# Graph layer: slots begin when the edges are sorted, with the last six basis tiles between them

**Profile.** How to read it: one execution, slowest core, us unless ns; L and a number is a source line. 1 busy time by engine, 2 the same in 40 slices (tenths; PEclk the granted TensorE clock), 3 DMA queues, 4 the chain that set the end, 5 groups by cost and what they waited for, 6 DMA issues and landing times.

```text
span 635.3 us, 6678 instructions
## 1 busy us (share of the span) xinstructions
PE 540.2 (85%) x2018; PEld 249.3 (39%) x2023; DVE 304.6 (48%) x760; ACT 210.0 (33%) x464; POOL 251.6 (40%) x211
## 2 busy tenths in 40 slices
PE   3657988895666699999988888969999999999996
PEld 0112322221210375555544333528844444444442
DVE  7982862005600188898996876355033201330033
ACT  0223111000000698778725876425210120001200
POOL 9377777777562699999940000000000000000000
PEclk9767999999778699999997999998999999999999
DMA  8995999999699900000000301971000000000001
GB/s 315 403 416 210 407 403 384 388 390 400 251 412 418 343 2 2 1 1 2 1 2 0 133 1 60 259 228 50 1 0 1 0 0 1 1 0 1 0 17 50
DMA packets 25586, 94.50 MB, mean 149 GB/s; under 512 B 4176, under 2 KB 6608, under 8 KB 18768
## 3 DMA queue, kind: packets, MB, share of 16 engines
q1 hardware_dynamic: 20880, 89.63, 37.2%
q0 software_dynamic: 4384, 4.43, 2.0%
q10 hardware_dynamic: 288, 0.03, 0.0%
HBM read 84.41 MB, written 9.67 MB: 148 GB/s over the span
## 4 chain that ended last, share of the span: by engine, by line
PE 67%; DMA 14%; DVE 9%; ACT 5%; issue 3%; another core or an unknown queue 1%; SPq 0%; DVEq 0%; ACTq 0%
PE ps L928 32%; PE ps L1039 16%; DMA ring<-whole 9%; PE ps L950 6%; DMA ring<-left 5%; PE ps L1127 4%; PE ps L1084 2%; PE ps L1049 2%; DVE dense L810 2%; PE ps L1072 1%; DVE dense L777 1%; DVE dense L662 1%; DVE neg_max L824 1%; ACT pool_mem L567 1%; PE ps L923 1%
## 5 line engine op out<-in xcount | busy, mean ns | idle before, releaser
L446 POOL DMA_INDIRECT edge_rows<-pool_mem x128 | 123.9, 968 | 53.6 <-issue 45.0
L810 DVE TENSOR_TENSOR dense<-ps,dense 128x160 f32 x384 | 103.1, 320 | 58.3 <-PE ps L1039 56.9
L950 PE MATMUL ps<-ring,wrows 128*32 128x512 f32 x576 | 92.5, 702 | 34.7 <-DMA ring<-whole 31.4
L1039 PE MATMUL ps<-ring,pool_mem 128*128 128x320 f32 x384 | 113.9, 450 | 6.1 <-ACT pool_mem L546 3.9
L292 POOL TENSOR_TENSOR ring<-pool_mem 128x1280 f32<-128x1280 f32 x48 | 110.8, 2335 | 17.7 <-PE ps L950 16.0
L1039 PEld LDWEIGHTS ps<-ring,pool_mem 128*128 128x128 f32 x384 | 67.7, 192 | 52.7 <-DVE dense L810 28.1
L928 PE MATMUL ps<-dense,qk 128*128 128x512 f32 x192 | 83.1, 592 | 0.0
L537 ACT ACTIVATE ring<-iota_f,pool_mem 128x128 f32<-128x128 f32 x192 | 61.2, 390 | 1.6
L950 PEld LDWEIGHTS ps<-ring,wrows 128*32 128x32 f32 x576 | 18.3, 118 | 98.9 <-DMA ring<-whole 38.1
L928 PEld LDWEIGHTS ps<-dense,qk 128*128 128x128 f32 x192 | 36.2, 190 | 44.0 <-issue 44.0
L928 PE MATMUL ps<-dense 128*128 128x512 f32 x96 | 46.6, 630 | 4.6 <-ACT dense L484 4.6
(11 more groups left out here) (145 smaller groups left out, 522.7 us busy)
## 6 DMA issues: line engine op xcount, KB each, us to landing
ring<-whole SPq DMA_DIRECT2D x48, 1024.0 KB, 9.0
ring<-left SPq DMA_DIRECT2D x16, 768.0 KB, 8.3
w_rows<-wrows SPq DMA_DIRECT2D x16, 256.0 KB, 8.1
dense<-w_rows SPq DMA_DIRECT2D x16, 256.0 KB
edge_rows<-dense POOLq DMA_DIRECT2D x2, 1296.0 KB, 10.4
pool_mem<-edge_rows SPq DMA_DIRECT2D x1, 2160.0 KB, 12.4
edge_rows<-pool_mem POOLq DMA_INDIRECT x128
dense<-w SPq DMA_DIRECT2D x4, 512.0 KB, 5.3
```

The costliest lines, as they stand in the source:

```text
L446: pool.indirect_dma_start(out=edge_rows, out_offset=bass.IndirectOffsetOnAxis(ap=edge_idx[:, j:j + 1], axis=0), in_=fields[:, j, :], in_of ...
L810: dve.tensor_tensor(to, got[:, own], to, ALU.add).then_inc(added, 1)
L950: last = mm(ps[32 * q:32 * q + 32, 4 + bank, :], att_blk[:, layer, v].rearrange("p t i -> p (t i)"), ring[:, k, block * C:(block + 1) * C] ...
L1039: mm(ps[:, s % SLOT_BANKS, 0:SLOT_W], targets[:, turn, :], rhs[:, turn, :], start=True, stop=True).then_inc(slot_mm, 1)
```

**Old kernel.**

| What | us |
| --- | --- |
| median of 3 runs (635.42 to 637.33) | 636.21 |
| the profiled execution's own time | 637.04 |
| its span in the profile | 635.3 |
| TensorE busy / its weight loads | 540.2 / 249.3 |
| VectorE busy | 304.6 |
| GpSimd busy | 251.6 |
| ScalarE busy | 210.0 |

**Computes.**

```python
edge_index = stack([src, dst])
x = layernorm(x + attention_and_ff(x, edge_attr_8, ..., row_index=src, col_index=dst))   # 8 heads, softmax over each row's edges
# relational layers, twice: 30 bases, 2 relations
w   = einsum('rb,bio->rio', att, basis)              # basis: (30, 512, 512), 31.5 MB for each layer
msg = where(edge_type == 0, gate0 * x[col] @ w[0], gate1 * x[col] @ w[1])
out = segment_sum(msg, row, num_segments=512) + x @ root + bias
```

**Change tried.** The right-hand sides move from the ring to the part of `qk` that later holds x1 and the heads, in three turns of four slots instead of four; the distances move to the space of `none`. With that, no slot buffer lies in the basis ring. TensorE multiplies 58 tiles ahead of the slots and the other six at the start of slot batches 1, 9, 17, 25, 33 and 41. The slots' banks are 0 to 3, 6 and 7. ScalarE waits for the scatter and issues the read-back of the edges, ahead of the eviction of set 13; sets 14 and 15 are evicted between the targets of the slots. The waits for the last basis tile are gone from GpSimd, ScalarE and VectorE.

```diff
--- before.py
+++ after.py
@@ -44,8 +44,9 @@
 SLOT_W = NM * BIN
 BATCH = 4
 BATCHES = NS // BATCH
-TURNS = 4
-SLOT_BANKS = 6
+TURNS, RHS_TURNS = 4, 3
+SLOT_BANKS = (0, 1, 2, 3, 6, 7)
+TILES_BESIDE_SLOTS, BATCHES_A_TILE = 6, 8
 GROUP = 16
 GROUPS = EC // GROUP
 PIECES = 4
@@ -190,10 +191,9 @@
         assert at <= POOL_WORDS
         in_bin = column_of(edges)
 
-        ring_flat = ring.rearrange("p k n -> p (k n)")
-        rhs, at = carve(ring_flat, 4 * C, [TURNS * BATCH, SLOT_W])
-        apart, at = carve(ring_flat, at, [2 * BATCH, P])
-        assert at <= 16 * C
+        rhs, at = carve(qk, H * N, [RHS_TURNS * BATCH, SLOT_W])
+        assert at <= 2 * H * N
+        apart = none[:, :, :].rearrange("p c n -> p (c n)").bitcast(F32).rearrange("p (k n) -> p k n", n=P)
 
         tri_f, at = carve(qk, (H + NC) * N, [P])
         ones_f, at = carve(qk, at, [P])
@@ -282,15 +282,22 @@
 
             return (even_probs, odd_probs)[h // 2 % 2][:, h % 2]
 
-        def batch_of(tile, batch):
-            turn = batch % TURNS * BATCH
+        def slots_batch_of_tile(n):
+
+            return (n - (2 * TILES - TILES_BESIDE_SLOTS)) * BATCHES_A_TILE + 1
+
+        def slot_bank(s):
+            return SLOT_BANKS[s % len(SLOT_BANKS)]
+
+        def batch_of(tile, batch, turns):
+            turn = batch % turns * BATCH
             return tile[:, turn:turn + BATCH, :]
 
         def slot_rhs(eng, b):
 
             own = slice(b * BATCH, (b + 1) * BATCH)
             eng.tensor_tensor(
-                batch_of(rhs, b).rearrange("p s (a r) -> p s a r", r=BIN),
+                batch_of(rhs, b, RHS_TURNS).rearrange("p s (a r) -> p s a r", r=BIN),
                 edges[:, own, 1:1 + NM].unsqueeze(3).to_broadcast([P, BATCH, NM, BIN]),
                 in_bin[:, own, :].unsqueeze(2).to_broadcast([P, BATCH, NM, BIN]), ALU.mult).then_inc(rhs_ready, 1)
 
@@ -338,12 +345,6 @@
                 for half in range(2):
                     store_set(1, m // RING + (half - 2), half)
                     load_set(1, m + half * RING)
-            for i in range(2):
-                sp.wait_ge(scattered[i], EC // 2 * 16)
-            sp.wait_ge(off_ready, 1)
-            by_slot = edge_rows.rearrange("(p s) f -> p s f", s=NS)
-            sp.dma_start(edges[:, 0:FIRST_SLOTS, :], by_slot[:, 0:FIRST_SLOTS]).then_inc(first_in, 16)
-            sp.dma_start(edges[:, FIRST_SLOTS:NS, :], by_slot[:, FIRST_SLOTS:NS]).then_inc(sorted_in, 16)
             for half in range(2):
                 store_set(1, SETS - 2 + half, half)
             sp.wait_ge(basis_mm, 2 * TILES + TILE0)
@@ -449,13 +450,12 @@
 
 
             pool.wait_ge(first_in, 16)
-            pool.wait_ge(basis_mm, 2 * TILES + TILE0)
             for b in range(BATCHES):
                 if b == FIRST_SLOTS // BATCH:
                     pool.wait_ge(sorted_in, 16)
-                if b >= TURNS:
-
-                    pool.wait_ge(slot_mm, BATCH * (b - TURNS + 1))
+                if b >= RHS_TURNS:
+
+                    pool.wait_ge(slot_mm, BATCH * (b - RHS_TURNS + 1))
                 slot_rhs(pool, b)
 
         @block.scalar
@@ -518,12 +518,19 @@
                     act.activation(k_t[:, m, :], ps[:, bank, :], ACT.Identity, bias=colv[:, 12 + m:13 + m]).then_inc(qk_ev, 1)
                 for n in evicted_after(g):
                     basis_rows(n % 2, n, 16 * (n // 2) if n >= 2 else None)
-            for n in range(evicted_after(3 * NC - 1)[-1] + 1, 2 * SETS):
+            last_sets = [n for n in range(2 * SETS) if (n + 1) * RING > 2 * TILES - TILES_BESIDE_SLOTS]
+            for n in range(evicted_after(3 * NC - 1)[-1] + 1, last_sets[0] - 1):
                 basis_rows(n % 2, n, 16 * (n // 2))
-
+            act.wait_ge(off_ready, 1)
+            for i in range(2):
+                act.wait_ge(scattered[i], EC // 2 * 16)
+            by_slot = edge_rows.rearrange("(p s) f -> p s f", s=NS)
+            act.dma_start(edges[:, 0:FIRST_SLOTS, :], by_slot[:, 0:FIRST_SLOTS]).then_inc(first_in, 16)
+            act.dma_start(edges[:, FIRST_SLOTS:NS, :], by_slot[:, FIRST_SLOTS:NS]).then_inc(sorted_in, 16)
+            n = last_sets[0] - 1
+            basis_rows(n % 2, n, 16 * (n // 2))
 
             act.wait_ge(first_in, 16)
-            act.wait_ge(basis_mm, 2 * TILES + TILE0)
 
             def distances(b):
 
@@ -543,14 +550,22 @@
                     act.wait_ge(slot_mm, BATCH * (b - TURNS + 1))
                 act.wait_ge(apart_ready, BATCH * (b + 1))
                 half = b % 2 * BATCH
-                act.activation(batch_of(targets, b), apart[:, half:half + BATCH, :], ACT.Relu, scale=-1.0, bias=1.0)\
+                act.activation(batch_of(targets, b, TURNS), apart[:, half:half + BATCH, :], ACT.Relu, scale=-1.0, bias=1.0)\
                     .then_inc(target_ready, 1)
 
             distances(0)
             for b in range(1, BATCHES):
                 distances(b)
                 near(b - 1)
+                for n in last_sets:
+
+                    if slots_batch_of_tile((n + 1) * RING - 1) == b - TURNS:
+                        basis_rows(n % 2, n, 16 * (n // 2))
             near(BATCHES - 1)
+            for n in last_sets:
+
+                if slots_batch_of_tile((n + 1) * RING - 1) >= BATCHES - TURNS:
+                    basis_rows(n % 2, n, 16 * (n // 2))
 
             def counts_turned(t, c):
 
@@ -791,8 +806,6 @@
             dve.tensor_scalar(no_edge[:, :], ident[:, :], NO_EDGE, None, ALU.mult).then_inc(mask_ready, 1)
 
             rows_of = dense[:, :].rearrange("p (a n) -> p a n", a=NM)
-            dve.wait_ge(first_in, 16)
-            dve.wait_ge(basis_mm, 2 * TILES + TILE0)
             for b in range(BATCHES):
                 if b % 2 == 0:
                     _, offsets = nc.values_load_multi_w_load_instructions(
@@ -801,7 +814,7 @@
                 for k in range(BATCH):
                     s = b * BATCH + k
                     dve.wait_ge(slot_mm, s + 1)
-                    got = ps[:, s % SLOT_BANKS, 0:SLOT_W].rearrange("p (a r) -> p a r", r=BIN)
+                    got = ps[:, slot_bank(s), 0:SLOT_W].rearrange("p (a r) -> p a r", r=BIN)
                     for half, added in enumerate((low_added, slot_added)):
                         own = slice(half * NM // 2, (half + 1) * NM // 2)
                         to = rows_of[:, own, bass.ds(offsets[b % 2 * BATCH + k], BIN)]
@@ -1022,21 +1035,24 @@
             for half, width in enumerate((P, NS - P)):
                 last = mm(ps[0:1, 0, half * P:half * P + width], slot_bin[:, half:half + 1], ident[:, 0:width], start=True, stop=True)
             last.then_inc(below_mm, 1)
-            while n < 2 * TILES:
+            while n < 2 * TILES - TILES_BESIDE_SLOTS:
                 any_tile(n)
                 n += 1
             pe.wait_ge(off_ready, 1)
             pe.wait_ge(qk_ev, 2 * NC)
-            pe.wait_ge(basis_ev, 2 * SETS + EV0)
 
             for s in range(NS):
                 if s % BATCH == 0:
+                    if n < 2 * TILES and slots_batch_of_tile(n) == s // BATCH:
+
+                        any_tile(n)
+                        n += 1
                     pe.wait_ge(target_ready, s // BATCH + 1)
                     pe.wait_ge(rhs_ready, s // BATCH + 1)
-                if s >= SLOT_BANKS:
-                    pe.wait_ge(slot_added, s - SLOT_BANKS + 1)
-                turn = s % (TURNS * BATCH)
-                mm(ps[:, s % SLOT_BANKS, 0:SLOT_W], targets[:, turn, :], rhs[:, turn, :], start=True, stop=True).then_inc(slot_mm, 1)
+                if s >= len(SLOT_BANKS):
+                    pe.wait_ge(slot_added, s - len(SLOT_BANKS) + 1)
+                mm(ps[:, slot_bank(s), 0:SLOT_W], targets[:, s % (TURNS * BATCH), :], rhs[:, s % (RHS_TURNS * BATCH), :],
+                   start=True, stop=True).then_inc(slot_mm, 1)
 
             pe.wait_ge(slot_added, NS)
             def scores(j):
@@ -1056,6 +1072,8 @@
             def turn_counts(t):
 
                 for c in range(NC):
+                    if t == 0 and c == 0:
+                        pe.wait_ge(basis_ev, 2 * SETS + EV0)
                     if t == 1:
                         pe.wait_ge(counts_ev, c + 1)
                     for r in range(NC):
```

**Forecast.** It took slots to wait for the last basis tiles and GpSimd to pace the slot stage. An earlier start (-7.5 us) plus the tiles' price (+3) gave -4.5 us, 631.7 us, range 627 to 636.5.

**Effect.** New time over old: 0.9879, so faster.

The changed kernel takes 628.36 us as a median (627.26 to 629.79) against 635.91 us before; the ratio is 0.9879 with a 95% interval of 0.9852 to 0.9906. The two profiled executions have spans of 626.2 and 635.3 us.

The account below looks back on a forecast made before the run.

Parts of the forecast that it names:

- The start: First slot of the slot stage: begins near 208 us instead of 215.72, about 7.5 us earlier, no longer waiting for the last tiles.
- GpSimd sets the pace of the slots: Slot stage: GpSimd's 48 batches of 2335 ns, 112.1 us in all, set its pace.
- The price of the tiles: Six tiles in the slot stage: TensorE needs about 115 to 116 us against GpSimd's 112, so some 3 us are paid.
- The strongest way to the other side: Slot stage: TensorE at its limit per slot, six tiles cost 16 us in full, about 645 us; chance of slower 0.15.

**Why the prediction came out low.**

The main cause of the 7.5 us (635.91 to 628.36, ratio 0.9879) is that the slots begin 8.9 us earlier, at 206.82 instead of 215.72 us in the traces, since they wait for the sorted edges and no longer for the last six basis tiles. The six tiles give back only 1.1 us, because they run mostly in time that TensorE spent waiting for VectorE. The prediction gave -4.5 us, 631.7, with the right direction and 628.36 inside its range. Its sum was 3 us short, step by step:

- **The start, forecast 7.5 us earlier, is 8.9 earlier.** The scatter landed at 199.86 (forecast 199). The first 432 KB of edges took 3.59 us to come back (forecast 5), and the first slot came 3.27 us later (forecast 3.9). The mechanism, a read-back of the edges ahead of the last set of basis loads, is as forecast; two terms were sized too long.
- **The buffers and the queue alone do not bring the gain.** With the same buffers and queue but all tiles multiplied ahead of the slots, the kernel took 635.94 us against 635.38 before (ratio interval 0.9937 to 1.0035): the read-back ran beside the last load, which took 12.47 us instead of 6.99, and the first slot came at 220.0. That it was no slower than before goes with a slot stage of 116.0 us instead of 118.6, begun at a granted clock of 1.00 (2.4 GHz) and with three batches of right-hand sides ready, and with 299.0 us behind the stage instead of 301.0.
- **"GpSimd sets the pace of the slots" was wrong.** GpSimd's products filled 73.9 of 75 us of the stage in the kernel before, which looked like the limit. With these products halved, the kernel before took as long (635.48 against 635.38) and the stage 118.9 us instead of 118.6. The pace was VectorE's: 4.28 us of adds and 0.45 us of idle time at a 0.596 us load of offsets, 4.73 us for eight slots, 113.5 us for 192. With the products halved and the offsets loaded once, the stage fell to 105.9 us. The Trainium skill, Perfetto Trace Analysis, Identifying the Most-Contended Engine, says to find the bottleneck among VectorE, ScalarE and GpSimd by occupancy. Here that points at GpSimd (73.9 us busy in 75, VectorE 67.5), and the run with halved products decides against it.
- **The price of the tiles, forecast 3 us, is about 1.1.** The 3 us were TensorE's sum (115 to 116 us) less GpSimd's (112.1). The wrong engine did little harm to this sum, by luck: GpSimd's 112.1 us lie close to VectorE's 113.5. TensorE's sum had two terms too large: a slot at 0.55 to 0.56 us, where it runs at 0.536 when nothing holds it, and a tile at 1.45 us, an average that includes tiles of the first third at the lower clock, where a tile of eight instructions took 1.00 us in mid-stage. What counts is room: at 0.591 us a slot against 0.536, TensorE had 192 x 0.055 = 10.6 us free (an estimate), and six tiles take about 8. The comparison with tiles cut to 32 of their 512 columns bears this out: the stage takes 119.7 us with full tiles and 118.2 with thin ones, and the wait for VectorE in 75 us of it is 7.6 us with full tiles and 19.6 with thin ones. Of the 1.5 us between the two stages, 0.5 lie ahead of the first tile and are not the tiles' doing. The first tile, 1.26 us against 0.20, stands in full, as the 64 slot matmuls behind it take 17.43 and 17.42 us; there TensorE does not yet wait for VectorE. From the second tile to the first score the stage took 96.40 us with full tiles and 96.47 with thin ones, so at full size the last five tiles cost no more than thin ones. With three right-hand-side turns instead of four, GpSimd waited 6.0 us in the stage of the kernel after; the profile shows no wait of TensorE for GpSimd there, but no run halved GpSimd's products in that kernel.
- **The strongest way to the other side did not come.** It had TensorE at its limit at each slot, so that six tiles at 2.7 us each, 16 us, stand in full in the stage. TensorE was not at its limit: the stage grew by 1.1 us.
- **Not forecast: 1.3 us behind the slots.** From first score to the end the traces have 301.0 us before and 299.7 after. In the kernel before, TensorE's granted clock was 0.50 (1.2 GHz) in 334 to 338 us, as the scores began; in the kernel after it was 0.75 in 326 to 330. The first four score matmuls took 2.08 us and 1.13. TensorE is idle for 2.4 us ahead of them in both, and so it is in the run with all tiles ahead, where the clock was 1.00 and 299.0 us were left to the end. In two other traces of kernels with the buffers of before the four matmuls took 2.08 us too, in a third, with 0.65 us of idle time, 1.13, and in the two other traces of kernels with the new buffers 1.13, so whether this part belongs to the change stays open.
- **The traces differ by 9.1 us and the medians by 7.5.** The profiled executions themselves took 637.04 us, 1.1 above the median before, and 627.93, 0.4 below the median after.

**What to carry to other kernels.**

When work is moved into a stage, its price is its time less the idle time of the engine that takes it up, and that idle time is set by the engine whose pace the stage keeps. Find that engine by the repeating pattern (here a stop every eight slots, with a register load at it), and test it by making the busiest-looking engine cheaper: if nothing moves, it was not the limit. When transfers are moved to another queue, look at what they then run beside; 2.6 MB of edges made a basis load that the slots waited for 5.5 us longer, and cost nothing where nobody waited.

**What the runs showed of the hardware.**

A register load by VectorE took longer with more values: 596 ns for eight, 1100 ns for sixteen (medians), so a larger load saved nothing here (634.56 us against 635.48). The Trainium skill, DMA: Bandwidth & Descriptors, Latency and other measured facts, puts a floor of about 600 ns under a `tensor_load`; the 596 ns of eight values agree, and the 1100 ns of sixteen show the part above it.

The 0.45 us that VectorE stood idle at each load were put down to TensorE in the profile. With the loads gone, this idle time fell from 7.6 to 0.2 us in 75 us while a product of TensorE took about as long (432 ns against 443), so the releaser named there was not the cause.
